# Gated linear attention: from two slots to a chain of four phases

## The reference, cut to the stage that changes

128 sequences of 63 tokens (padded to 64), 128 channels. The stage is the third attention of the tower; the one behind it is an attention with a convolution in front and a top-16 choice.

## Time and profile before

| what | us |
|---|---|
| median of 3 runs | 4737.27 |
| the profiled execution, its time | 4731.17 |
| the profiled execution, its span | 4729.2 |
| TensorE (PE) busy, whole span | 3922.8 (83%) |
| VectorE (DVE) busy, whole span | 2967.1 (63%) |
| ScalarE (ACT) busy, whole span | 1874.1 (40%) |
| gated attention, stretch 2325 to 2985 us: PE / DVE / ACT busy | 477.07 / 411.48 / 266.46 of 660 |
| next stage, stretch 3060 to 3480 us: PE / DVE / ACT busy | 304.66 / 387.67 / 254.43 of 420 |

### The profile page before, as it was taken

One profiled execution on the slowest core, in us unless ns is written; L12 is line 12 of the kernel. 1 busy time (PEld: TensorE's weight loads), 2 busy tenths in 40 slices (PEclk: granted clock), 3 DMA queues, 4 the chain that ended last, 5 costly groups with the idle time before them and its releaser, 6 DMA issues.

```text
span 4729.2 us, 100504 instructions
## 1 busy us (share of the span) xinstructions
PE 3922.8 (83%) x34649; PEld 2696.8 (57%) x34649; DVE 2967.1 (63%) x12211; ACT 1874.1 (40%) x3648; POOL 790.2 (17%) x815
## 2 busy tenths in 40 slices
PE   8999979999779699988677777677778888888795
PEld 3444446666567466666544444455456655565695
DVE  6777746666556477763466666699985556765212
ACT  0000036665445344424444434465654433333232
POOL 0000001111145122226500000000000002222353
PEclk9999989999889799989888888787789988988897
DMA  8101000000067111107500000000000000000466
GB/s 353 13 10 20 10 11 15 14 14 14 14 196 215 58 37 37 29 23 217 157 10 13 13 13 4 9 2 1 1 6 0 0 3 17 17 15 19 155 213 212
DMA packets 120824, 258.13 MB, mean 55 GB/s; under 512 B 21198, under 2 KB 64462, under 8 KB 118030
## 3 DMA queue, kind: packets, MB, share of 16 engines
q1 hardware_dynamic: 94862, 202.06, 14.1%
q0 software_dynamic: 25728, 53.53, 3.3%
HBM read 159.03 MB, written 96.47 MB: 54 GB/s over the span
## 4 chain that ended last, share of the span: by engine, by line
PE 52%; DVE 24%; ACT 10%; issue 8%; SPq 2%; DMA 2%; POOL 1%; DVEq 1%; ACTq 0%; POOLq 0%
PE bank L2529 11%; PE bank L1943 5%; PE bank L420 5%; DVE a L1306 4%; PE bank L328 3%; PE bank L349 3%; PE bank L1955 3%; DVE small L1301 3%; PE bank L2325 1%; PE bank L1097 1%; PE bank L371 1%; DVE rm_mid L464 1%; DVE stats L263 1%; PE bank L2320 1%; PE bank L1517 1%
## 5 line engine op out<-in xcount | busy, mean ns | idle before, releaser
L1867 POOL DMA_INDIRECT xs<-pr,where x192 | 187.8, 978 | 2961.3 <-DVE where L2130 2904.3
L2529 PE MATMUL bank<-w_big,pr 128*128 128x512 f32 x1260 | 553.0, 594 | 0.0
L1886 POOL DMA_INDIRECT ys<-qk,y_where x420 | 402.1, 957 | 318.7 <-DVE qk L2224 118.7
L328 PE MATMUL bank<-ones_b 128*128 128x512 bf16 x1440 | 382.7, 394 | 45.3 <-issue 37.1
L2529 PEld LDWEIGHTS bank<-w_big,pr 128*128 128x128 f32 x1260 | 235.3, 191 | 273.0 <-issue 273.0
L1943 PE MATMUL bank<-xT,w_big 128*128 128x256 f32 x1400 | 354.6, 393 | 43.5 <-ACT xT L2017 22.6
L420 PEld LDWEIGHTS bank<-v,pt 128*64 128x64 f32 x5120 | 323.5, 151 | 73.1 <-issue 73.0
L420 PE MATMUL bank<-v,pt 128*64 128x34 f32 x5120 | 331.9, 236 | 39.7 <-issue 28.7
L1943 PEld LDWEIGHTS bank<-xT,w_big 128*128 128x128 f32 x1400 | 252.3, 192 | 94.5 <-ACT xT L2017 38.9
L1867 POOL DMA_INDIRECT xs<-qk,where x192 | 190.4, 992 | 611.3 <-DVE where L2130 560.1
L1955 PE MATMUL bank<-w_big,pr 128*128 128x128 f32 x2240 | 284.2, 275 | 1.4 <-DVE pr L2210 1.4
(11 more groups left out here) (398 smaller groups left out, 8007.3 us busy)
## 6 DMA issues: line engine op xcount, KB each, us to landing
w_big<-in_L3M SPq DMA_DIRECT2D x70, 512.0 KB
xs<-h SPq DMA_DIRECT2D x16, 2112.0 KB, 49.1
w_big<-in_L0M SPq DMA_DIRECT2D x70, 450.0 KB
qk<-xs SPq DMA_DIRECT2D x210, 132.0 KB, 2.4
a<-ys SPq DMA_DIRECT2D x48, 512.0 KB, 4.1
w_big<-in_L1M SPq DMA_DIRECT2D x70, 321.0 KB
ys<-qk,y_where POOLq DMA_INDIRECT x420
tokens<-a SPq DMA_DIRECT2D x7, 576.0 KB, 2.8
```

Of the source, the lines that this page charges most:

```text
L328: pe.matmul(bank, g.ones_b[:, :], g.ones_b[:, :].unsqueeze(1).to_broadcast([P, GT, P]), start=True, stop=True)
L1867: pool.indirect_dma_start(out=g.xs, out_offset=bass.IndirectOffsetOnAxis(ap=g.where[r][:, 2 * tile + k:2 * tile + k + 1], axis=0), in_=pay ...
L1886: pool.indirect_dma_start(out=g.ys, out_offset=bass.IndirectOffsetOnAxis(ap=g.y_where[c % RING][:, j:j + 1], axis=0), in_=tile_y(g, c)[:, ...
L2529: ins = pe.matmul(g.ps[s][:, 2 + half, :], g.pr[s][0:rows, k * P:(k + 1) * P], w[0:rows, k, half * 512:(half + 1) * 512], start=(k == 0), ...
```

```diff
-    "L2A": [("qk", 4 * D), ("gk1", GR), ("gk2", 2 * D), ...
+    "L2A": [("qk", 4 * D), ("gk1", D), ("gk2", 2 * D), ...
-LINKS = {"L2A": 27}
-SCHEDULE = {
-    "L2A": (19, "0101000010100100100011111010101011010111101011001100"),
-}
+    "L2A": ((0, 10, 20, 28, 38), "22231200201023213303003311301233100111"),
-CHAINED = ("L2F", "L3A")
-WARM = {"L2F": {}, ...
+CHAINED = ("L2A", "L2F", "L3A")
+WARM = {"L2A": {"scores": 1, "weigh": 3, "turn": 3}, "L2F": {}, ...
+def l2a_fold_pe(g, pe):
+    pe.wait_ge(g.slot_free, g.n0["L2A"] + SLOTS)
+    pe.matmul(g.ps[HEADF][:, 0, 0:2 * D], w("gk1")[0:GR, :], w("gk2")[0:GR, :], start=True, stop=True).then_inc(g.l_fold_pe, 1)
...
+def l2a_fold_dve(g, v):
+    v.tensor_scalar(w("wo"), w("wo"), w("rms"), None, ALU.mult).then_inc(g.l_fold, 1)
+    v.wait_ge(g.l_fold_pe, 1)
+    v.tensor_copy(w("gk2"), g.ps[HEADF][:, 0, 0:2 * D]).then_inc(g.l_fold, 1)
...
 def l2a_pe(g, pe):
-                pe.matmul(g.ps[s][0:GR, 0, :], w("gk1"), g.xT[s][:, :], start=True, stop=True).then_inc(g.l_low_done, 1)
-                for c in range(2):
-                    ins = pe.matmul(g.ps[s][:, c, :], w("gk2")[0:GR, c * P:(c + 1) * P], g.oT[s][0:GR, :], start=True, stop=True)
+            return pe.matmul(g.ps[head][:, 0, :], w("gk2")[:, c * P:(c + 1) * P], g.xT[head][:, :], start=True, stop=True)
...
+            if level == 10:
+                wait_for(pe, g.l_silu_ready, 2 * (j - 1))
+                pe.wait_ge(g.xT_ready, f)
+                project_qk_pe(g, pe, mid, w("qk")).then_inc(g.l_qk_done, 1)
+            if level == 12:
+                pe.wait_ge(g.l_qk_ready, 2 * j - 1)
+                rows_half("v", 0).then_inc(g.l_v_done, 1)
...
+            if level == 20:
+                wait_for(pe, g.l_weighed, 2 * (j - 1))
+                pe.wait_ge(g.l_qk_ready, 2 * j)
+                pe.sem_inc(g.wait_carrier_pe, 1)
+                keep_warm_pe(g, pe, g.ps[tail][:, 0, :], warm.get("scores", 0))
...
-    pairs(g, pe, group, *SCHEDULE["L2A"])
+    phased(g, pe, "L2A", group)
...
 def l2a_act(g, a):
+                chain.group(t)
+                rate(1)
+                a.preload_act_table_set("natural_log_exp_and_others")
+                a.wait_ge(g.l_z_ready, 2 * j)
+                chain(a.activation(neg, z, ACT.Abs))
+                chain(a.activation(neg, neg, ACT.Exp, scale=-1.0))
+                a.activation(neg, neg, ACT.Ln, bias=1.0).then_inc(g.l_log_ready, 1)
+                chain.end()
...
 def l2a_dve(g, v):
-                for c in range(2):
-                    ins = v.tensor_scalar(z[:, c * 512:(c + 1) * 512], g.ps[s][:, c, :], w("gkb")[:, c:c + 1], None, ALU.add)
-                link(ins)
-                v.scalar_tensor_tensor(neg, z, -1.0, z, ALU.mult, ALU.min).then_inc(g.l_gk_read, 1)
...
-                v.tensor_copy(g.qk[s][:, 2:4, :], g.ps[s][:, 2:4, :]).then_inc(g.l_ogT_ready_v, 1)
...
 def l2f_pe(g, pe):
-                    ins = pe.matmul(g.ps[head][:, 1, :], taps[tap], raw[:, tap:tap + GTOK], start=(tap == 0), stop=(tap == 2))
+                    ins = pe.matmul(g.ps[head][:, 0, :], taps[tap], raw[:, tap:tap + GTOK], start=(tap == 0), stop=(tap == 2))
...
+                pe.wait_ge(g.l_silu_ready, 2 * g.groups)
```

More of the change, by code:

```diff
@@ L100, in end @@
         assert self.k == self.per_group, ("links in a group:", self.k)
[L103 to L149, removed]
 FRONT, MID_, TAIL = 2, 4, 6
@@ L163 @@
 }
-CHAINED = ("L2F", "L3A")
-WARM = {"L2F": {}, "L3A": {"front": 1, "weigh": 3, "out": 4}, "L3F": {"front": 1, "scores": 8, "weigh": 4, "proj": 3, "rows": 8, "logits": 5}}
+CHAINED = ("L2A", "L2F", "L3A")
+WARM = {"L2A": {"scores": 1, "weigh": 3, "turn": 3}, "L2F": {}, "L3A": {"front": 1, "weigh": 3, "out": 4}, "L3F": {"front": 1, "scores": 8, "weigh": 4, "proj": 3, "rows": 8, "logits": 5}}
 def phased(g, eng, stage, body):
@@ L1229, in group @@
     def group(t, par):
-        head, mid, tail = HEADF + par, MIDF + par, TAILF + par
+        head, mid, tail = HEADF + par, MIDF + par, TAILT + par
         f, j, k, kk = g.f0["L2F"] + t + 1, t + 1, g.k0["L2F"] + t + 1, g.k0["L2F"] - g.unturned + t + 1
         rows = lambda ap: ap.rearrange("p (r j) -> p r j", j=SEQ)
-        score, copy = rows(g.pr[mid]), rows(g.pr[par][:, :])
+        score, copy = rows(g.pr[mid]), rows(g.pt[par][:, :])
         def exponents(part):
@@ L1247, in step @@
                 a.wait_ge(g.f_conv_done, j)
-                a.activation(g.xT[head][:, :], g.ps[head][:, 1, :], ACT.Identity, bias=w("convb")).then_inc(g.f_conv_ready, 1)
+                a.activation(g.xT[head][:, :], g.ps[head][:, 0, :], ACT.Identity, bias=w("convb")).then_inc(g.f_conv_ready, 1)
             if level == 7:
@@ L1292, in group @@
     def group(t, par):
-        head, mid, tail = HEADF + par, MIDF + par, TAILF + par
+        head, mid, tail = HEADF + par, MIDF + par, TAILT + par
         n, f, j, k, kk = g.n0["L2F"] + t + 1, g.f0["L2F"] + t + 1, t + 1, g.k0["L2F"] + t + 1, g.k0["L2F"] - g.unturned + t + 1
         rows = lambda ap: ap.rearrange("p (r j) -> p r j", j=SEQ)
-        score, copy, left = rows(g.pr[mid]), rows(g.pr[par][:, :]), rows(l2f_left(g))
+        score, copy, left = rows(g.pr[mid]), rows(g.pt[par][:, :]), rows(l2f_left(g))
         best = [g.small[i][:, :].rearrange("p (r e) -> p r e", e=8) for i in range(2)]
@@ L2283, with l2a_exps, l2a_scratch, l2a_gate @@
 MID = SEQ // 2 - 1
[L2286 to L2291, removed]
+def l2a_exps(g, par):
+    return g.pr[par][:, 0:1024], g.pr[par][:, 1024:2048]
+def l2a_scratch(g):
+    flat = g.a[:, 32:48, :].rearrange("p t d -> p (t d)")
+    return flat[:, 0:1024], flat[:, 1024:2048]
+def l2a_gate(g, par):
+    return g.a[:, 16 * par:16 * par + 16, :].rearrange("p t d -> p (t d)")
@@ new lines, in l2a_gated, with l2a_squares @@
+def l2a_gated(g, par):
+    return g.w_big[:, 1024 + 2048 * par:3072 + 2048 * par]
+def l2a_squares(g):
+    return [g.oT[0][:, :], g.oT[1][:, :], g.xn[0][:, :, :].rearrange("p t d -> p (t d)"), g.xn[1][:, :, :].rearrange("p t d -> p (t d)")]
+def l2a_fold_pe(g, pe):
+    w = lambda name: g.w("L2A", name)
+    pe.wait_ge(g.slot_free, g.n0["L2A"] + SLOTS)
+    pe.matmul(g.ps[HEADF][:, 0, 0:2 * D], w("gk1")[0:GR, :], w("gk2")[0:GR, :], start=True, stop=True).then_inc(g.l_fold_pe, 1)
+    pe.wait_ge(g.l_fold, 2)
@@ L2294, in l2a_pe, with group, rate, rows_half @@
+def l2a_fold_dve(g, v):
+    w = lambda name: g.w("L2A", name)
+    v.tensor_scalar(w("wo"), w("wo"), w("rms"), None, ALU.mult).then_inc(g.l_fold, 1)
+    v.wait_ge(g.l_fold_pe, 1)
+    v.tensor_copy(w("gk2"), g.ps[HEADF][:, 0, 0:2 * D]).then_inc(g.l_fold, 1)
 def l2a_pe(g, pe):
     w = lambda name: g.w("L2A", name)
-    def group(t, s, i):
+    warm = WARM["L2A"]
+    l2a_fold_pe(g, pe)
+    def group(t, par):
+        head, mid, tail = HEADF + par, MIDF + par, TAILF + par
         n, f, j = g.n0["L2A"] + t + 1, g.f0["L2A"] + t + 1, t + 1
-        og = l2a_gate(g, s)
+        outer = g.ps[head][:, 1, :]
+        def rate(c):
+            return pe.matmul(g.ps[head][:, 0, :], w("gk2")[:, c * P:(c + 1) * P], g.xT[head][:, :], start=True, stop=True)
+        def rows_half(name, half):
+            for i in (2 * half, 2 * half + 1):
+                ins = pe.matmul(g.ps[mid][:, i, :], g.xT[mid][:, i * P:(i + 1) * P], w(name), start=True, stop=True)
+            return ins
+        def weigh_half(half):
+            for tile in (2 * half, 2 * half + 1):
+                for h in range(GH):
+                    for sq in range(2):
+                        rows, at = slice(64 * sq, 64 * sq + 64), (tile * 2 + h // 2) * SEQ
+                        ins = pe.matmul(g.ps[tail][rows, tile % 2, h * GV:(h + 1) * GV], g.of[h % 2][rows, at:at + SEQ],
+                                        g.pt[par][rows, tile * 512 + h * GV:tile * 512 + (h + 1) * GV], start=True, stop=True)
+            return ins
@@ L2312, in step @@
[L2312 to L2328, removed]
+                rate(0).then_inc(g.l_gk_done, 1)
+            if level == 6:
+                pe.wait_ge(g.l_z_ready, 2 * j - 1)
+                rate(1).then_inc(g.l_gk_done, 1)
@@ new lines, in step @@
+            if level == 10:
[5 more added lines that the diff above has]
+                rows_half("v", 0).then_inc(g.l_v_done, 1)
+            if level == 14:
+                pe.wait_ge(g.l_qk_ready, 2 * j)
+                rows_half("v", 1).then_inc(g.l_v_done, 1)
+            if level == 16:
+                pe.wait_ge(g.l_v_ready, 2 * j - 1)
+                rows_half("g", 0).then_inc(g.l_g_done, 1)
@@ L2333, in step @@
                         for tile in range(GT):
-                            for par in range(2):
-                                rows, cols = slice(64 * par, 64 * par + 64), slice(tile * P + sq * SEQ, tile * P + sq * SEQ + SEQ)
+                            for half in range(2):
+                                rows, cols = slice(64 * half, 64 * half + 64), slice(tile * P + sq * SEQ, tile * P + sq * SEQ + SEQ)
```

(159 more changed lines are left out.)

122 lines of the change are left out of this document (26 added, 96 removed).

## The result

The changed kernel takes 4526.62 us (median of 4, 4524.81 to 4531.82) beside 4734.24 us for the kernel before (median of 4): a ratio of 0.9563, 95% interval 0.9552 to 0.9574, some 208 us less. The profiled executions span 4729.2 us and 4523.9 us, 205.3 us apart.

A forecast was written before the change was run, and what follows sets the result against it. Waits through one slot's PSUM set the old pace; with four groups under way TensorE sets the end at 32 us a group. Saving 15 x 8.5 = 128 us, with the ends about cancelling, gives 4737 - 128, near 4608 us, range 4560 to 4675.

The forecast's parts named there:

- What bounds the stage: Gated attention before: no engine full; the chain through one slot's PSUM sets the pace, TensorE idle 84.2 us behind scaled q and k.
- My work for VectorE: Gated attention: VectorE loses bias, a copy and about 2 us of normalising and negating, leaving some 20.5 us a group.
- 32 us a group: Gated attention: TensorE sets the end; allowing for waits, a group takes 32 us instead of 40.5, an estimate.
- my figure for TensorE's work: Gated attention: without the narrow gate product, with seven fillers, about 30.5 us a group at clock 0.85, perhaps 27 if it rises.
- my 128: Gated attention: 15 turns, each 8.5 us shorter, save 128 us.
- The fillers: Gated attention: seven filler products a group added to TensorE's work, within its about 30.5 us.
- The ends: Stage end, 2985 to 3030 us: overlap with the next stage wins about 20 us; a fill of three turns costs about as much.
- The engines that were not full: Gated attention: ScalarE gains pieces of about 5 us, loses two of four 1.28 us table loads: some 19.5 us a group.
- The other way round: Strongest rival: one shared set of four banks and fixed phase order stretch turns to 44 us, about 4790 us; chance of slower 0.06.

## Why the prediction was right in its direction and wrong in its size

The forecast was 4608 us, range 4560 to 4675; the kernel took 4526.62 us, ratio 0.9563 (0.9552 to 0.9574).

**Main cause of the outcome.** A group's turn in the gated attention (the time from one group to the next) fell from 40.2 to 27.7 us, 187 of the 205 us by which the profiled spans differ, because the levels of four groups, the pieces of their work, are mixed in one order and keep TensorE busy 92% of the time at a clock of 1.00 instead of 73% at 0.85. With that order replaced by phase after phase, all else as changed, a turn took 62.5 us and the kernel 5071.49 us (one run). With the mixed order kept and the group's old work put back, a turn took 33.8 us and the kernel 4620.97 us. So the gain cannot be had without the order: the new staging with the old work brings 96 us of the 187, and the lighter work another 91 us within it. The other parts of the staging (PSUM split by phase, handing on in halves) were not run apart from the order, and what the lighter work would bring in the old order of two slots was not tried.

**What bounds the stage: right.** I said that no engine was full and that waits between TensorE and VectorE set the pace. TensorE's idle time behind the scaled q and k, 84.2 us before, is gone after. My work for VectorE (20.5 us a group) and ScalarE (19.5) came near the 21.7 and 19.1 measured.

**The step that failed: 32 us a group.** I took TensorE's work at "about 30.5 us at the present clock of 0.85, perhaps 27 if the clock rises", and added 1.5 us of waits to the slower figure. Measured are 25.5 us of TensorE and 2.2 us of idle time in a turn of 27.7: the waits were about right, and my figure for TensorE's work was 5 us too long. The clock that I counted with belonged to an engine that stands still a quarter of the time, and those pauses were what the change removes. Before, the value projection came behind the wait of 84.2 us and took 892 ns on the mean, the gate projection, behind 21.6 us, 634; after, the two take 606. With eight instructions of each a group that is 8 x (892 + 634 - 2 x 606) = 2.5 us by the means, an estimate, half of the 5. The 15 steps between 16 groups then bring 187 us and not 128, which is 59 of the 77 us by which the two traces' difference of 205.3 us exceeds my 128.

**The fillers: not the reason.** I counted them as work only. A rival reading after the result was that they hold the clock up. Without them the clock was 0.99, a turn 27.75 us (416.2/15) and the kernel 4523.94 us (ratio 0.9545, 0.9523 to 0.9567): they neither cost nor bring anything that can be measured. The Trainium skill's page "TensorE: Matmul & The Clock Gate" (Part 1: The HAM clock gate) says that the throttled state is the default and activity releases it. The traces agree in the main: 0.73 with TensorE idle for 359 of 850 us, 0.85 before, 0.99 on real work alone.

**The ends: wrong, by 18 us.** I set 20 us won by overlapping the end of the stage with the next against 20 us lost in a longer fill. The first centred sums come only 6.9 us later, and from the last of them to the end the kernel is 25.1 us shorter. These sums stand in the first of the four phases, so the two numbers do not part fill and overlap as I did; only their sum compares. With the stage not chained, that last part was 1769.2 us instead of 1747.5, and the kernel took 4546.5 us: chaining is worth some 13 to 20 us by ratios and medians, though the intervals of the ratios overlap.

**The engines that were not full: underrated.** I counted ScalarE's loads and moved pieces only as busy time on an engine with room. With two table loads more a group, and ScalarE busy 266 of 370 us, the kernel took 4554.22 us, 28 us more by the medians: both loads stood on the chain that ended last, which runs from ScalarE's logarithm over VectorE's sums back to ScalarE, and TensorE waited 27 us instead of 5 for ScalarE to empty its banks. The Trainium skill's page "ScalarE: Activation LUTs" (Table sets: the hidden batching unit) says that one set holds both exponential and logarithm, so that the two need one load. The trace agrees: two loads of 1283 ns a group where there were four. The two gate products through 16 channels, back by themselves, cost 32 us (4558.5 us), more than the narrow product's 1.2 us a turn: the clock was 0.97, and a projection's mean was 654 ns instead of 606.

**The other way round: not here.** My strongest rival had the single set of four banks stretch a turn to 44 us. With this order it does not. With the phases one after another a turn took 62.5 us, but only 71.4 of TensorE's 359 us of idle time stood at those banks, waiting for VectorE to take q and k out.

## What to carry to other kernels

When a change is meant to remove waits, cost the engine that will set the end at the durations that it shows where it is busy, not at a mean over a stretch with pauses in it. Four groups under way were worth nothing here (62.5 us a turn) without an order in which each engine finds another group's piece ready (27.7 us): judge the order string as part of the algorithm. Once the turn is tight, count a microsecond on an engine that is not full as one on the path until a run, or the chain that ended last, says otherwise.

## What the runs showed of the hardware

- A table load can stand behind a wait or ahead of it, and only ahead of it does the wait hide it. With four loads put back into the new order, ScalarE stood idle 40.6 us until VectorE's sums (L2483), and the 1283 ns load came behind that wait, in 12 of the 16 groups. In the kernel before, the load of the same exponential went ahead of its wait in all 16; what decides the place is not shown:

```profile
L2393 ACT ACT_TABLE_LOAD x16 | 20.5, 1283 | 0.3
...
L2393 ACT ACTIVATE pr<-pr 128x1024 f32<-128x1024 f32 x16 | 16.9, 1056 | 51.6 <-DVE pr L2449 51.6
```

- Two more loads a turn, 2.57 us on an engine 69% busy without them, lengthened the turn by 2.0 us.
- TensorE's clock in the stage was 1.00 with 92% busy, 1.00 with 87% (four loads) and 0.99 with 87% (no fillers), but 0.97 with the gate products through 16 channels, though TensorE was busy 94% then; and 0.73 with 58% busy. Busy share alone does not order them; why the clock fell to 0.97 is not shown.
